# TensorE's order within a slot of a fused attention loop: weigh the former unit's chunk, then compute this unit's scores

**Profiler page.** The page is one execution under the profiler, slowest core; times in us unless marked ns, Lnnn a source line. Parts: engine busy times, 40 slices in busy tenths (PEclk is TensorE's granted clock), DMA queues, the critical chain, the costliest instruction groups (busy, mean ns, idle before and its releaser), DMA issues. The chain is left out here.

```text
span 1574.0 us, 25624 instructions
## 1 busy us (share of the span) xinstructions
PE 1541.9 (98%) x8912; PEld 1267.5 (81%) x8912; DVE 1198.5 (76%) x1777; ACT 1030.6 (65%) x1746; POOL 912.1 (58%) x590
## 2 busy tenths in 40 slices
PE   7899999999999999999999999999999999889999
PEld 6688888888888888888888888888888876568888
DVE  4778787887778787878788878787878798875555
ACT  4767766777677666776677667666776766653332
POOL 3756665766666666666665656666666655741220
PEclk9999999999999999999999999999999999999999
DMA  6202020111111111111111111111111100201110
GB/s 214 79 14 76 12 78 11 54 37 44 46 45 37 54 37 53 37 42 48 43 47 43 47 43 47 43 48 43 48 42 48 35 13 18 62 18 45 40 40 27
DMA packets 61925, 73.03 MB, mean 46 GB/s; under 512 B 4080, under 2 KB 60656, under 8 KB 61808
## 3 DMA queue, kind: packets, MB, share of 16 engines
q1 hardware_dynamic: 61808, 71.53, 14.8%
HBM read 70.47 MB, written 1.05 MB: 45 GB/s over the span
## 5 line engine op out<-in xcount | busy, mean ns | idle before, releaser
L315 POOL TENSOR_TENSOR pT_lo<-pex,pT_hi 128x512 fp32r<-128x512 f32 (+1 forms) x416 | 566.2, 1362 | 460.3 <-ACT pT_hi L414 456.9
L408 ACT ACTIVATE sT<-ps_s 128x512 f32<-128x512 f32 x416 | 247.9, 596 | 369.4 <-DVE smax L568 312.1
L568 DVE TENSOR_TENSOR smax<-ps_s,smax 128x512 f32<-128x512 f32 (+1 forms) x352 | 241.4, 686 | 164.6 <-PE ps_s L681 159.9
L525 DVE TENSOR_TENSOR acc<-acc,pex 128x512 f32<-128x512 f32 (+1 forms) x352 | 343.3, 975 | 0.2
L702 PE MATMUL ps_o<-pT_hi,ctx_hi 128*128 128x512 f32 x832 | 332.2, 399 | 3.0 <-POOL pT_lo L315 2.9
L681 PE MATMUL ps_s<-qk_hi,ctxT_hi 128*128 128x512 f32 x832 | 333.0, 400 | 2.0 <-ACT sT L408 1.4
L681 PE MATMUL ps_s<-qk_lo,ctxT_hi 128*128 128x512 f32 x832 | 324.6, 390 | 0.0
L681 PE MATMUL ps_s<-qk_hi,ctxT_lo 128*128 128x512 f32 x832 | 324.1, 390 | 0.0
L702 PE MATMUL ps_o<-pT_lo,ctx_hi 128*128 128x512 f32 x768 | 299.4, 390 | 0.0
L702 PE MATMUL ps_o<-pT_hi,ctx_lo 128*128 128x512 f32 x768 | 299.3, 390 | 0.0
L557 DVE TENSOR_TENSOR pex<-sT,ps_m 128x512 f32<-128x512 f32 x416 | 280.9, 676 | 19.7 <-PE ps_m L722 14.6
(11 more groups left out here) (181 smaller groups left out, 1887.0 us busy)
## 6 DMA issues: line engine op xcount, KB each, us to landing
ctxT_raw<-in_ctxT_dram SPq DMA_DIRECT2D x64, 416.0 KB, 3.6
ctx_raw<-in_ctx_dram SPq DMA_DIRECT2D x64, 384.0 KB, 3.7
w_raw<-in_experts_dram SPq DMA_DIRECT2D x10, 768.0 KB, 4.8
ctx_raw<-in_tail_dram SPq DMA_DIRECT2D x16, 128.0 KB, 4.4
wq<-in_Wq_dram SPq DMA_DIRECT2D x2, 512.0 KB, 6.2
wkT<-in_WkT_dram SPq DMA_DIRECT2D x2, 512.0 KB, 7.0
ctx_raw<-in_tail_dram SPq DMA_DIRECT2D x16, 64.0 KB, 4.4
wv<-in_Wv_dram SPq DMA_DIRECT2D x1, 1024.0 KB, 7.0
```

The source lines that it names most:

```text
L315: pool.tensor_tensor(pT_lo[0:w, m0 % NH_, :], pex[0:w, m0 % NP_, :], pT_hi[0:w, m0 % NH_, :].bitcast(F32), ALU.subtract).then_inc(lo_done, 1)
L408: act.activation(sT[:, c, :], ps_s[:, BANK[c], :], ACT.Copy).then_inc(s_ready, 1)
L525: dve.tensor_tensor(acc[0:wk, :], q, p, ALU.add).then_inc(acc_done, 1)
L568: dve.tensor_tensor(smax[0:w, :], ps_s[0:w, BANK[c], :], before, ALU.max).then_inc(max_done, 1)
```

**Starting point.**

| what | value |
|---|---|
| median of three runs | 1576.78 us (1575.8 to 1577.73) |
| profiled execution: time, span | 1575.79 us, 1574.0 us |
| PE (TensorE matmul) busy | 1541.9 us, 98% of the span |
| DVE (VectorE) busy | 1198.5 us, 76% |
| ACT (ScalarE) busy | 1030.6 us, 65% |
| POOL (GpSimd) busy | 912.1 us, 58% |
| granted TensorE clock, mean | 0.998 |

**Reference program.**

```python
q = (x @ Wq).reshape(B, L, H, DH).transpose(0, 2, 1, 3)
k = (context @ Wk).reshape(B, R, H, DH).transpose(0, 2, 1, 3)
v = (context @ Wv).reshape(B, R, H, DH).transpose(0, 2, 1, 3)
scores = jnp.einsum('bhld,bhrd->bhlr', q, k) * SCALE
attn = jax.nn.softmax(scores, axis=-1)
out = jnp.einsum('bhlr,bhrd->bhld', attn, v)
...
return out @ Wo
```

**Modification.** In slots c >= 3 the call that weighs the former unit's chunk c - 3 stands ahead of the scores, not behind the scores and the small products that follow them. In slots 0 to 2 nothing moves. In slot 3 the weighing of chunk 0, the first after ps_o is copied out, now follows the scores of slot 2 directly.

```diff
@@ -703,6 +703,8 @@
                                              start=k == 0 and o == 0, stop=k == NC - 1 and o == 1)
                     last.then_inc(pv_done, 1)
 
+                if weighed(u0) and c >= LAG:
+                    weigh(u0 - 1, c - LAG)
                 if scored(u0):
                     scores()
                 if weighed(u0) and c == 0:
@@ -747,8 +749,6 @@
                             pe.wait_ge(fxn_ready, k + 1)
                             last = pe.transpose(ps_s[:, 2 * t, P * k:P * k + P], front.xn[:, k, P * t:P * t + P], ident[:])
                     last.then_inc(fxnT_ps, 1)
-                if weighed(u0) and c >= LAG:
-                    weigh(u0 - 1, c - LAG)
                 if u0 == NU and c in (5, 7, 9):
                     make_front(c // 2 - 2)
                 if u0 == NU + 1 and c == 4:
```

**After the run.** The edit cost 3.8% of the run time.

The changed kernel takes 1636.9 us (median of four runs) against 1576.4 us for the kernel before on the same chip: a ratio of 1.0384, 95% interval 1.0371 to 1.0397, or 60.5 us more. The span grew from 1574.0 to 1633.4 us, with the same 8912 matmuls.

A forecast was written before the change was run, and what follows sets the result against it. The prediction took TensorE to bound the loop and added 20 us of waits at chunk 0 and 6 us of other late results to 1576.8 us, giving 1603 us, range 1590 to 1618, with a 0.90 chance of slower.

The forecast's parts named there:

- TensorE bounds the loop: Whole loop: TensorE's waits, 2.9 us ahead of the weighing and 1.4 ahead of the scores, cap any gain.
- TensorE stops at chunk 0 for the copy: Chunk 0, even units: weighing due at 738.71, ScalarE's copy of ps_o ends at 739.54; 0.9 us wait with signal delay.
- In odd units 0.45 us: Chunk 0, odd units: copy ends at 780.58, weighing due at 780.18; 0.4 us wait, 0.45 with signal delay.
- 13.5 + 6.8 = 20 us at chunk 0: Sum of the chunk 0 waits for ScalarE's copy over 15 even units (13.5 us) and 15 odd units (6.8 us).
- A second loss of 0.2 us a unit, 6 us: Weighing two matmul blocks sooner after the scores: pT_lo sometimes late beside splits or reciprocals, the maximum at unit ends.
- The other side, 1573 us: Earlier weighing frees pT and pex, ScalarE copies a microsecond earlier, no chunk 0 wait: 1573 us; chance of faster 0.03.

**Why the prediction was right in direction and too small.**

The change moved six matmuls per slot ahead of six others on an engine that was 98% busy. The main cause of the 60.5 us: chunk 0 of each unit may be weighed only when the former unit's sums have been copied out of PSUM, and it now follows slot 2's scores directly, so TensorE stops for ScalarE's copy (25.7 us of idle time in 24 stops, 32.8 us of growth with what a stop costs beyond that). Most of the rest, about 18 us, is TensorE coming too soon for other engines' results in slots 5 to 10 of two units of four (u0 % 4 = 2 and 3). With chunk 0 alone put back behind the scores the kernel took 1605.3 us in place of 1636.9; with chunk 0 alone moved it took 1607.6 us, 30 us over the kernel before. The growth of slots below is taken from the start times of the matmuls, against the kernel before.

- *TensorE bounds the loop, and the change can gain no more than a few microseconds of waits.* Right; nothing was gained, and the scores' wait for their buffer went from 1.4 to 2.0 us.
- *TensorE stops at chunk 0 for the copy; 0.9 us in even units.* The mechanism was right, the size a little low: slots 3 and 4, where chunks 0 and 1 are weighed, grew by 1.07. The listed idle time is 0.81, but the start came 0.96 later than due, 0.14 of it between the end of the copy and the start (0.05 had been put in as a signal's delay, without a row), and a stopped pipeline needs about 0.1 to run at its pitch of 0.227 again. Over 31 stops of this kind the kernel with chunk 0 alone moved lost 29.1 us for 21.8 us of listed idle time.
- *In odd units 0.45 us, since ScalarE reaches the copy no sooner and what it does before it depends on slots 0 and 1, which stay as they are.* This step failed twice. The 0.45 was read in one odd unit, with u0 % 4 = 3, where the copy began 1.18 us after slot 2's scores; in the other odd units it began 1.43 us after them, and with chunk 0 alone moved the two kinds grew by 0.66 and 0.87. And the copy did not stay where it was. Slots 0 and 1 kept their order, but the work of slot 12 that runs into them came one block later, and with it, by 1.4 us, GpSimd's context split. With u0 % 4 = 3 the split now starts 0.03 us ahead of VectorE's sum of chunk 12, which took 2.37 us and not 1.10; the copy was 1.25 us later and slots 3 and 4 grew by 1.93. In the other odd units the sum starts 0.13 us ahead of the split and takes 0.68 and not 1.35; the copy came 0.70 us sooner, and the growth is 0.21. With the split moved one slot later the kernel took 1626.2 us, 10.8 less. In these slots the loss of one kind and the gain of the other cancel in part: 32.8 us in place of the 29.1 of chunk 0 alone. The Trainium skill ("SBUF — State Buffer", section "SBUF: two separate sides") says that a VectorE operation with two SBUF inputs and a GpSimd operation that reads SBUF share a pair of ports as an exclusive lock, and that the first to start holds it for its whole instruction. The trace agrees: the sum that began behind the split ended at 811.58, 0.55 us after the split's end at 811.03, and the one that began ahead of it kept its 0.68. The kernel before shows the same, with sums that ended 0.54 and 0.53 us after a split that was running when they began.
- *13.5 + 6.8 = 20 us at chunk 0.* Measured 32.8 us in units 2 to 32, and 2.7 in unit 1, which has no such copy to wait for. Most of what was missing, 9 us, is the price of a stop and the kind of odd unit left out, as chunk 0 alone cost 29.1.
- *A second loss of 0.2 us a unit, 6 us, where the chain has a split or a reciprocal to do.* The term mis-sized most, put in without a row behind it: 24 us. It isn't spread over the units; those with u0 % 4 = 0 and 1 lost nothing there, though they have splits and a reciprocal too. With u0 % 4 = 2 it was 1.8 us a unit and with 3 it was 0.8, and 1.6 once chunk 0 no longer delayed TensorE; the remaining 5 to 6 us lie at the two ends of the loop. In these two kinds TensorE works on the next queries, and their slots hold waits that the forecast had left out, for the reciprocal (0.3 us) and for the tokens that ScalarE copies only after its work on slot 6's scores and a split (1.0 us), beside a late pT_lo (1.06). With chunks 0 to 7 of these units in their old order and chunk 0 back everywhere the kernel took 1580.2 us, 1.0014 times before. Why the units with u0 % 4 = 0, which make query products too, lose nothing stays open.
- *1590 to 1618 us.* Missed by 19 us at the upper end: 15 of the 34 us that were short lie in slots 3 and 4, the rest in the slots with the queries and at the loop's two ends.
- *The other side, 1573 us, by ScalarE reaching the copy sooner as pT and pex come free sooner.* The copy did come 0.70 us sooner in one kind of four, and chunk 0 hardly waited there; but VectorE's sum beside the split accounts for that (0.68 us in place of 1.35), and in even units the copy began as long after slot 2's scores as before (1.6 us). Moved ahead of the exponential by hand, the copy gave back 24.4 us.

**What to carry to other kernels.**

Where one engine alternates two products in steady state, swapping them doesn't change the work but shortens one distance and lengthens the other. Look at the seams, the first chunk after an accumulator is copied out and the slots with extra work, and compare each producer's end with the new due time. A stop of a full matmul pipeline cost its listed idle time plus about a quarter of a microsecond here (1.07 for a listed 0.81, 29.1 for 21.8 over 31 stops); count how often it recurs. Don't take the producers' times from the old trace as fixed: they are paced by the product that moved back, and a shift by one block changed which of two engines' operations began first. Read more than one instance of a stage, too: two odd units of the same loop differed by 0.25 us in the time that the forecast rested on.

**What the runs showed of the hardware.**

Which of two operations that start within 0.13 us of each other comes first decided between 0.68 and 2.37 us for the same sum on VectorE beside a split of 1.85 to 2.26 us on GpSimd, and with it 1.7 us of TensorE's time in slots 3 and 4 of a unit (growth of 1.93 against 0.21).

The busy time of TensorE rose by 15.4 us (1541.9 to 1557.3) with the same matmuls, so part of its stops is booked as busy time, and the share of 95% hides it. The Trainium skill ("Perfetto Trace Analysis", section "Tensor Engine Instruction (MATMUL, LD_WEIGHTS)") says that the end of a matmul is estimated by the profiler and not observed. No run here shows where a matmul really ends; what the trace shows is that a first matmul after a stop is listed with 0.47 us and one in the stream with 0.39 while starts lie 0.23 apart. Start times are the ones to count.
